# Weighing of the o groups at later steps, one copy on another engine and one set of transposes moved, in a graph-convolution and attention kernel

### What is the reference?

```python
x = _layernorm(x + _L0_gnn_ref(x, adj, ...))        # relu(batchnorm(adj @ (x @ W[top1])))
# attention layer, per batch
q, k, v = split_heads(x @ Wq.T), split_heads(x @ Wk.T), split_heads(x @ Wv.T)
a = einsum('bhnd,bhmd->bhnm', q, k) * scale + (adj + adj)[:, None]
p = softmax(where(any(a != 0, -1), a, -inf)); p = where(isnan(p), 0, p)
o = einsum('bhnm,bhmd->bhnd', p, v).transpose(0, 2, 1, 3).reshape(B, N, D)
x = _layernorm(x + o @ Wo.T)
```

### Which lines change?

The weighing of groups 0, 1 and 2 (spread_rows and weigh on VectorE) stands at the end of steps 5, 9 and 13 and no longer in steps 4, 8 and 12; in the last batch group 2 stays in step 12. The high halves of groups 1 and 2 move from steps 8 and 12 to 11 and 14 (last batch: 11 and 12), each low half one step behind. The weighing of group 3 stays in step 0 of the next batch. In step 7 ScalarE, in place of VectorE, copies the fourth head's transposed probabilities. In step 5 the y transposes stand behind the second half of the slot's projection, not ahead of it.

```diff
+Y_LATE = 5
-OT_STEPS = {0: 3, 6: 0, 8: 1, 12: 2}
-ACT_COPIES_3 = (1, 4, 5, 6)
+OT_STEPS = {0: 3, 6: 0, 11: 1, 14: 2}
+LAST_OT_STEPS = {0: 3, 6: 0, 11: 1, 12: 2}
+def ot_steps(b):
+    return LAST_OT_STEPS if b == B - 1 else OT_STEPS
+def weigh_steps(b):
+    return {0: 3, 5: 0, 9: 1, (12 if b == B - 1 else 13): 2}
+ACT_COPIES_3 = (1, 4, 5, 6, 7)
...
 # TensorE
+                    def next_y_rows():
+                        pe.wait_ge(*reader[other])
+                        y_rows(b + 1, Y_STEPS[s], dense_bank[other], 1 - par)
+                        reader[other] = (y_sum, NT * (b + 1) + Y_STEPS[s] + 1)
...
                     prob_transpose(b, s, 1)
-                    if s in Y_STEPS and not last:
-                        pe.wait_ge(*reader[other])
-                        y_rows(b + 1, Y_STEPS[s], dense_bank[other], 1 - par)
-                        reader[other] = (y_sum, NT * (b + 1) + Y_STEPS[s] + 1)
+                    if s in Y_STEPS and s != Y_LATE and not last:
+                        next_y_rows()
...
                     if not late:
                         dense_half(1)
+                    if s == Y_LATE and not last:
+                        next_y_rows()
...
 # ScalarE
-                    if s in OT_STEPS and not (first and s == 0):
-                        oT_high(b if s else b - 1, OT_STEPS[s])
+                    if s in ot_steps(b) and not (first and s == 0):
+                        oT_high(b if s else b - 1, ot_steps(b)[s])
...
 # VectorE
-                    if s > 1 and s - 1 in OT_STEPS:
-                        oT_low(b, OT_STEPS[s - 1])
-                    if group_end:
-                        spread_rows(gb, gg)
-                        weigh(gb, gg)
+                    if s > 1 and s - 1 in ot_steps(b):
+                        oT_low(b, ot_steps(b)[s - 1])
+                    if s == 12 and last:
+                        spread_rows(b, weigh_steps(b)[s])
+                        weigh(b, weigh_steps(b)[s])
                     if s == 0 and not first:
-                        oT_low(b - 1, OT_STEPS[s])
+                        spread_rows(b - 1, G - 1)
+                        weigh(b - 1, G - 1)
+                        oT_low(b - 1, G - 1)
                     if s in Y_STEPS and not last:
                         add_y(b + 1, Y_STEPS[s], y_bank[Y_STEPS[s]])
                         x1_stats(b + 1, Y_STEPS[s])
                     if s in XT_MIDDLE and not last:
                         xT_low(b + 1, XT_MIDDLE[s], xT_bank[XT_MIDDLE[s]])
+                    if s % NT == 1 and s in weigh_steps(b):
+                        spread_rows(b, weigh_steps(b)[s])
+                        weigh(b, weigh_steps(b)[s])
```

More of the change, by code:

```diff
@@ L1256, in batch @@
                     ahead = not (last and ns == 0)
-                    group_end = s % NT == 0 and not (first and s == 0)
-                    gb, gg = (b, s // NT - 1) if s > 0 else (b - 1, G - 1)
                     if s > 0 and dve_copies_2(b, s - 1):
```

### What did one profiled run look like?

How to read it: one execution, slowest core, us unless ns; L and a number is a source line. 1 busy time by engine, 2 the same in 40 slices (tenths; PEclk the granted TensorE clock), 3 DMA queues, 4 the chain that set the end, 5 groups by cost and what they waited for, 6 DMA issues and landing times.

```text
span 2210.0 us, 42637 instructions
## 1 busy us (share of the span) xinstructions
PE 2102.4 (95%) x14435; PEld 1666.0 (75%) x14435; DVE 1643.7 (74%) x4532; ACT 1542.3 (70%) x3501; POOL 263.1 (12%) x659
## 2 busy tenths in 40 slices
PE   6999999689999999999999999999999999999996
PEld 5778887467777777777777777777777777777774
DVE  5887877376868686868686868686868686868676
ACT  3544443287777777777777777777777777777774
POOL 0000000110202020202020202020202020202011
PEclk9999999799999999999999999999999999999999
DMA  6444342687877777877777777787877777777771
GB/s 235 159 156 153 127 158 85 121 144 126 143 136 133 130 140 127 142 133 136 131 138 132 138 131 136 132 139 129 141 130 137 133 136 133 136 132 135 128 105 44
DMA packets 149012, 297.21 MB, mean 134 GB/s; under 512 B 14514, under 2 KB 14546, under 8 KB 148690
## 3 DMA queue, kind: packets, MB, share of 16 engines
q1 hardware_dynamic: 137490, 256.97, 62.0%
q0 software_dynamic: 11328, 37.76, 6.3%
HBM read 110.12 MB, written 50.33 MB: 73 GB/s over the span
## 4 chain that ended last, share of the span: by engine, by line
PE 67%; issue 15%; ACT 8%; DVE 8%; DMA 1%; POOL 0%; SPq 0%; DVEq 0%; ACTq 0%; POOLq 0%
PE bank L618 26%; PE bank L661 16%; PE bank L648 11%; PE bank L633 9%; ACT prob L886 4%; PE bank L538 2%; ACT probT L786 2%; DVE prob L1180 2%; PE bank L555 2%; DVE z L1145 1%; PE bank L590 1%; DVE st_ln L1138 1%; DVE recip L1211 1%; DMA qp<-stage_q 1%; ACT v L860 1%
## 5 line engine op out<-in xcount | busy, mean ns | idle before, releaser
L886 ACT ACTIVATE prob<-prob,neg_max 128x512 f32<-128x512 f32 x1024 | 731.4, 724 | 8.8 <-DVE neg_max L1189 5.1
L1180 DVE CUSTOM_DVE_ANT_0 prob<-bank,adj_sb 128x512 f32<-128x512 f32 x1024 | 656.8, 685 | 107.7 <-PE bank L633 105.6
L786 ACT ACTIVATE probT<-bank 128x512 f32<-128x512 f32 x824 | 455.2, 594 | 325.3 <-PE bank L661 323.4
L661 PE MATMUL bank<-ident,prob 128*128 128x128 f32 x4096 | 543.7, 275 | 21.7 <-ACT probT L786 20.4
L661 PEld LDWEIGHTS bank<-ident,prob 128*128 128x128 f32 x4096 | 464.7, 140 | 126.1 <-issue 44.5
L633 PE MATMUL bank<-kp,qp 128*128 128x512 f32 x1024 | 347.1, 420 | 11.0 <-DVE row_max L1180 8.7
L1194 DVE COPY probT<-bank 128x512 f32<-128x512 f32 x200 | 136.3, 685 | 224.8 <-PE bank L661 224.8
L648 PE MATMUL bank<-probT,v 128*32 128x256 f32 x4096 | 247.6, 382 | 12.9 <-DVE probT L1194 12.1
L633 PEld LDWEIGHTS bank<-kp,qp 128*128 128x128 f32 x1024 | 175.9, 189 | 48.2 <-DVE row_max L1180 19.9
L648 PEld LDWEIGHTS bank<-probT,v 128*32 128x32 f32 x4096 | 123.2, 109 | 113.3 <-issue 50.0
L618 PE MATMUL bank<-xT,wkT 128*128 128x512 f32 x768 | 204.7, 403 | 1.5 <-DVE xT L959 1.5
(11 more groups left out here) (114 smaller groups left out, 2049.3 us busy)
## 6 DMA issues: line engine op xcount, KB each, us to landing
kp<-stage_k SPq DMA_DIRECT2D x256, 256.0 KB, 6.8
qp<-stage_q SPq DMA_DIRECT2D x256, 256.0 KB, 8.7
x_raw<-in_x_dram SPq DMA_DIRECT2D x16, 1024.0 KB, 7.6
adj_raw<-in_adj_t_dram SPq DMA_DIRECT2D x16, 1024.0 KB, 9.7
outT_spill<-outT SPq DMA_DIRECT2D x16, 1024.0 KB, 5.1
v<-outT_spill SPq DMA_DIRECT2D x16, 1024.0 KB, 15.8
z<-in_x_dram POOLq DMA_DIRECT2D x64, 256.0 KB, 4.2
adj_sb<-in_adj_dram SPq DMA_DIRECT2D x64, 256.0 KB, 8.9
```

Source lines behind the costliest of these rows:

```text
L661: ins = nc.tensor.transpose(t_bank[j % 2][:, mt * P:(mt + 1) * P], prob[:, s % 2, j, mt * P:(mt + 1) * P], ident[:, :])
L786: return nc.scalar.activation(dst, src, ACT.Copy, scale=scale)
L886: nc.scalar.activation(prob[:, s % 2, j, :], prob[:, s % 2, j, :], ACT.Exp, scale=2.0, bias=neg_max[:, s % 2, j:j + 1], accum_out=row_sum[ ...
L1180: nc.vector.tensor_tensor_reduce(prob[:, s % 2, j, :], s_bank[j][:, :], adj_sb[:, t, :], 1.0, LOWEST, ALU.add, ALU.max, row_max[:, g % 2, ...
```

### How fast was the old version?

| | before |
|---|---|
| time, median of 3 runs | 2214.29 us (2213.61 to 2214.35) |
| profiled execution: its time / its span | 2211.86 us / 2210.0 us |
| TensorE (PE) busy | 2102.4 us, 95% |
| VectorE (DVE) busy | 1643.7 us, 74% |
| ScalarE (ACT) busy | 1542.3 us, 70% |
| chain that ended last | PE 67%, issue 15%, ACT 8%, DVE 8% |
| mean granted TensorE clock | 0.99 |

### What happened to the run time?

Change in run time: -0.32%.

The changed kernel takes 2206.18 us (median of 6 runs, 2205.2 to 2209.47) against 2214.08 us for the kernel before (6 runs, 2212.6 to 2214.69): a ratio of 0.9968, 95% interval 0.9955 to 0.998, or 7.9 us less. The forecast was 2202 us, 2187 to 2212.

What follows compares the result with a forecast made beforehand. TensorE was taken to bound the kernel where the change acts: 2.25 us of vanished waits less a new 1.4 us wait gives 0.85 us a batch, 12 to 13 us in all, so 2202 us, range 2187 to 2212.

Steps and rivals of the forecast that it cites:

- The gain between steps 8 and 12: TensorE's waits of 0.8 us at step 8 (fourth-head copy) and 1.1 us at step 9 (ScalarE's copies) both go.
- The step 9 wait: TensorE's 1.1 us a batch for ScalarE's copies of transposed probabilities at step 9, claimed to go with the high half at step 11.
- The wait in step 6: New TensorE wait of about 1.4 us a batch for the bank of the fourth head's scores, held until VectorE's first row maximum.
- the lateness of VectorE: First row maximum of step 6 claimed about 1.95 us later: 1.2 (y addition) + 1.67 (spreading, weighing) - 0.92 (idle).
- the 0.35 us wait: TensorE's wait ahead of step 5's y transposes, claimed to go: 0.35 us a batch.
- the other two weighings: Weighings at the ends of steps 9 and 13, claimed to be absorbed by VectorE's idle time.
- its 0.85 us a batch: Claimed net gain per batch: 2.25 us of vanished waits less a new 1.4 us wait in step 6.
- the other two terms: The 0.8 and 1.1 us waits going at steps 8 and 9; the new 1.4 us step 6 wait against the vanished 0.35 us.
- 2.25 us of waits a batch: TensorE's three repeated waits, 1.1 us at step 9, 0.8 at step 8, 0.35 ahead of step 5's y transposes, all claimed to go.

### Why was the prediction right, and what it missed?

**The main cause.** The kernel became 7.9 us faster (2214.08 to 2206.18 us) because TensorE, which sets the time, lost one wait and most of another between steps 8 and 12. That stretch fell from 31.50 to 29.70 us a batch, 1.80 us or 27 us in 15 batches. Two other stretches took 20 us of it back: 0.76 us a batch between steps 4 and 8, and 0.54 us between steps 12 and 0.

**The gain between steps 8 and 12: forecast 1.9 us a batch, measured 1.80.** It has two sources, each shown by putting it back. With the copy of step 7 alone put back on VectorE, the stretch took 0.87 us more and the kernel 2222.3 us. With only the weighing and the high half of group 1 put back in step 8, it took 1.10 us more and the kernel 2215.41 us. Together that is 0.17 us more than the 1.80: with only the second put back TensorE waits for ScalarE's copies a second time in step 9, 0.18 us, which the kernel before doesn't. The first works because ScalarE copies the fourth head straight behind the third, where VectorE first had a low half, a y addition and its statistics to finish. The second works because ScalarE runs its instructions in order: before, a 0.63 us copy stood 2.03 us in step 8 waiting for the weighing, and everything behind it came late in step 9. The Trainium skill says as much in "Perfetto Trace Analysis", section "Tensor Engine Instruction (MATMUL, LD_WEIGHTS)": the execution queues of VectorE and ScalarE are strict first in, first out. The trace agrees, with those 2.03 us. Which of the two moves, the weighing or the high half, would have done without the other is not shown. The step 9 wait did not vanish as forecast, it fell from 1.1 to 0.40 us.

**The wait in step 6: forecast 1.4 us, measured 1.02.** The reason was right: 1.67 us of spreading and weighing of group 0 behind a y addition that starts later, so that TensorE waits for a bank that VectorE's row maximum frees. Mis-sized was the lateness of VectorE. Two roundings of the forecast were loose (1.63 less 0.35 is 1.28, put in as 1.2; 1030.5 less 1029.0 is 1.5, put in as 1.4), but the larger error is elsewhere. Counted from the scores of step 5, the y addition started 0.83 us later (5.35 us behind them, 4.52 before), where 1.2 us were put in, because the projection half overlaps its neighbours (1.62 us long, it is followed after 1.46 us); spreading and weighing took 1.56 us. So the first maximum came 1.40 us later (8.48 us behind the scores, 7.08 before) and not 1.95. Less the 0.35 us wait that went, the stretch was to grow by 1.05 us and grew by 0.76. Both parts are needed. With the weighing of group 0 back in step 4 the stretch fell to 26.27 us and the kernel to 2190.48 us; with the y transposes back ahead of the half projection, to 26.84 us and 2197.74 us. Either of these two moves without the other is faster than both.

**What was missed: 0.54 us a batch between steps 12 and 0.** The prediction took the other two weighings, of groups 1 and 2, as absorbed by VectorE's idle time, and put the new places of the high halves at nothing. That was right for the weighing: with that of group 2 in step 13 and only the high half of group 1 moved from step 11 to 10, the stretch took 26.10 us, as in the kernel before. It failed to ask where that high half lands. In step 11 this 0.63 us copy stands ahead of ScalarE's staging of k0, the first quarter of the next batch's k. The transfers that pack k0 start 0.53 us later, the DMA engines are then busy without a gap, with the packing of k0 and q0 above all, for the 18 us up to step 15, and TensorE waits for them there: 0.68 us in the batch looked at, 0.15 in the same batch of the kernel before. Fifteen times 0.54 is 8.1 us. Had the prediction counted it, its 0.85 us a batch would have been 0.31; the other two terms came out 0.19 better together, which gives the 0.51 measured (to the rounding). So the forecast gain of 12 to 13 us was over half again too large, and it was that close in part because a loss left out and a loss set too high stood against each other.

**Why so large a gain moved the time so little.** Of 2.25 us of waits a batch that were to go, about 2.0 are there after: 1.02 us for a row maximum and about 0.6 us for packed k0 and q0 are new, 0.4 us for ScalarE's copies is what is left of an old one. The best of the kernels tried, the changed one with the weighing of group 0 left in step 4, is 24.6 us faster than the kernel before on its chip. Its combination with the high half in step 10 wasn't tried.

### What carries over to other kernels?

Moving work off an engine's late instruction is half a change; the other half is what stands behind its new place. Look there for the next instruction that feeds a long chain, above all one that starts a transfer: 0.63 us ahead of a staging copy cost 0.54 us of TensorE 20 us later. Two moves that each fit into an engine's idle time may not fit together, so add up all that lands in one step before the instruction that another engine is waiting for.

### What did the runs show of the hardware?

A wait that the profile puts down to "issue" was a wait for transfers: it moved with the start of k0's packing and not with any engine's work. These transfers move little while they keep the DMA engines busy, 122 to 133 GB/s in most slices of 2 us, where the row loads behind them reach 371 to 388 GB/s in a slice with the engines as busy. Each packing transfer writes 32 partitions. The Trainium skill states in "SBUF — State Buffer", section "Door 1: The DMA port swizzle", that 32 partitions reach 8 of the 16 DMA ports; by an estimate from that, half the ports would account for a factor of two, and the runs show nearly three. No run here varied the number of partitions.

In the last batch, which has no projections of a next one, TensorE has longer waits, and its clock can fall. In the kernel with the weighing of group 0 in step 4 it waited 2.46 us for a row maximum there. The granted clock in the stretches from then on was 0.82 and 0.76 (means; from 2132 to 2134 us it was 0.52, nearly all at the lower level of 1.2 GHz), then again 1.00 (columns: stretch, us, busy PE, granted clock, DMA share, GB/s):

```profile
2118.00:2128.00 10.00, 7.81 (x68) 1.00 1.08 157
2128.00:2132.00 4.00, 2.92 (x33) 0.82 1.06 222
2132.00:2136.00 4.00, 3.83 (x23) 0.76 0.23 81
2136.00:2142.00 6.00, 4.34 (x32) 1.00 0.01 3
```

The same 32 products with v that take 1.93 us at the full clock took 2.71 us, and the stretch from step 8 to 12 of that batch 22.88 us. With the high half of group 1 in step 10 they took 3.58 us, and the stretch 23.04; with it in step 12, 2.84 us and 22.87. The program of the last batch is the same in these two kernels as in the changed one. Yet after the change alone, and with step 5's y transposes put back ahead of the projection half, a wait of 2.45 us at the same place was followed by a granted clock of 1.00, and the stretch took 21.41 us. What decides it is not shown, and each figure is that of one execution. So about 1.5 us of a time here can depend on whether the clock falls in the last batch, and a difference of that size between two kernels is not explained by their waits alone.
